# Counts in two bf16 parts in place of inverse counts in three, in the near-row gather of a graph network's tensor-product phase

## What was changed

The near table carries the counts (at least 1) instead of their inverses. Counts are whole numbers, which two bf16 parts hold exactly, so the third part holds the features alone: its matmul moves 16 columns a node instead of 24 and adds into the feature columns of the PSUM rows. The reciprocal of the whole table no longer stands ahead of the store of the node rows; the table for the far gathers takes its reciprocal straight into its staging room. Behind the pick, the copy of the 24 inverse counts of the three near tiles becomes a reciprocal of the 24 counts.

```diff
-        node_parts1 = reuse(3 * BLOCK * ROW1 // 2).bitcast(BF16).rearrange("p (k w) -> p k w", k=3)
+        node_parts1 = reuse(BLOCK * ROW1).bitcast(BF16).rearrange("p (k w) -> p k w", k=2)
+        node_lows1 = reuse(BLOCK * F // 2).bitcast(BF16).rearrange("p (n f) -> p n f", f=F)
...
                         for k in range(3):
-                            mm = pe.matmul(near_rows_ps[ph][s][:, t, 0:end - first, :].rearrange("p a f -> p (a f)"),
-                                           near_one_hot[s][:, g, t * EP:(t + 1) * EP],
-                                           parts_of[:, k, first * f:end * f], start=g == 0 and k == 0, stop=g == 1 and k == 2)
+                            into = near_rows_ps[ph][s][:, t, 0:end - first, :]
+                            if ph == "l1" and k == 2:
+                                mm = pe.matmul(into[:, :, 0:F], near_one_hot[s][:, g, t * EP:(t + 1) * EP],
+                                               node_lows1[0:NEAR_NP, first:end, :], start=False, stop=g == 1)
+                            else:
+                                mm = pe.matmul(into.rearrange("p a f -> p (a f)"), near_one_hot[s][:, g, t * EP:(t + 1) * EP],
+                                               parts_of[:, k, first * f:end * f], start=g == 0 and k == 0, stop=g == 1 and k == 2)
...
-            def split_nodes(source, into, left, event):
+            def split_nodes(source, into, left, event, lows=None):
...
-                link(dve.tensor_tensor(part[2], left, part[1], ALU.subtract), event)
+                if lows is None:
+                    link(dve.tensor_tensor(into[:, 2, :], left, part[1], ALU.subtract), event)
+                else:
+                    features = [v.rearrange("p (n f) -> p n f", f=ROW1)[:, :, 0:F] for v in (left, part[1])]
+                    link(dve.tensor_tensor(lows, features[0], features[1], ALU.subtract), event)
...
                 if ph == "l1":
-                    dve.tensor_copy(near_inverse[:, s, 0:count], rows[:, :, 0, F:ROW1])
+                    dve.reciprocal(near_inverse[:, s, 0:count], rows[:, :, 0, F:ROW1])
...
-            dve.tensor_copy(node_rows1[0:NP, :, 0:F], h[:])
-            link(dve.reciprocal(node_rows1[0:NP, :, F:ROW1], node_rows1[0:NP, :, F:ROW1]), "l1_rows_made")
-            dve.tensor_copy(stage1[:, :, RELATIONS * F:], node_rows1[0:NP, :, F:ROW1]).then_inc(ev("inverse_counts"), 1)
+            link(dve.tensor_copy(node_rows1[0:NP, :, 0:F], h[:]), "l1_rows_made")
+            dve.reciprocal(stage1[:, :, RELATIONS * F:], node_rows1[0:NP, :, F:ROW1]).then_inc(ev("inverse_counts"), 1)
```

More of the change, by code:

```diff
@@ L1372, in _ @@
             pairs_of_ends(dve, l0)
-            def split_nodes(source, into, left, event):
-                part = [into[:, k, :] for k in range(3)]
+            def split_nodes(source, into, left, event, lows=None):
+                part = [into[:, k, :] for k in range(2)]
                 link(dve.tensor_copy(part[0], source))
@@ L1515, in _ @@
             dve.wait_ge(ev("l1_nodes_in"), 16)
-            split_nodes(near_nodes1[0:NEAR_NP], node_parts1[0:NEAR_NP], node_left[:], "l1_parts_ready")
+            split_nodes(near_nodes1[0:NEAR_NP], node_parts1[0:NEAR_NP], node_left[:], "l1_parts_ready", node_lows1[0:NEAR_NP])
             def l1(chunk, pair, s):
```

## The program it belongs to

```python
# second layer
x_j = node_features[col]
m = jnp.einsum('ei,ej,ijh->eh', x_j, edge_attr_e3nn, W_msg_tp) * norm_msg_tp
m = jax.nn.silu(m)
m = m @ W_msg_lin * norm_lin
agg = jax.ops.segment_sum(m, row, num_segments=n_nodes)
...
# third layer, for each edge
cnt = jnp.zeros((num_nodes, NUM_RELATIONS), x.dtype).at[dst, edge_type].add(1.0)
norm = 1.0 / jnp.maximum(cnt[dst, edge_type], 1.0)
agg = jax.ops.segment_sum(msg * norm[:, None], dst, num_segments=num_nodes)
```

## Where the time went without the edit

| | |
|---|---|
| time, median of 3 runs (lowest to highest) | 4507.49 us (4498.54 to 4508.41) |
| the profiled execution: its time, its span | 4501.9 us, 4500.1 us |
| busy share of the span: TensorE, VectorE, ScalarE, GpSimd | 97%, 91%, 72%, 73% |
| 1700 to 1900 us (tensor-product phase): TensorE busy | 200.00 of 200 us, granted clock 1.00 |
| same stretch: VectorE, ScalarE, GpSimd busy | 187.33, 146.96, 149.66 us |
| ScalarE's silu of the far tiles (L1061) | 271 ns each |
| matmuls of the near gather (L832) in the phase | 1800, of 312 and 288 columns |

### Its profile

The page is one execution under the profiler, slowest core; times in us unless marked ns, Lnnn a source line. Parts: engine busy times, 40 slices in busy tenths (PEclk is TensorE's granted clock), DMA queues, the critical chain, the costliest instruction groups (busy, mean ns, idle before and its releaser), DMA issues.

```text
span 4500.1 us, 107824 instructions
## 1 busy us (share of the span) xinstructions
PE 4356.4 (97%) x30591; PEld 3250.0 (72%) x30591; DVE 4096.3 (91%) x11848; ACT 3221.3 (72%) x5358; POOL 3273.1 (73%) x2516
## 2 busy tenths in 40 slices
PE   7999999999998999999999999999999998999998
PEld 5777777777775777777767777777777776666666
DVE  7999999999997999999979999997999998888888
ACT  5777777777774777777757777776777776677777
POOL 6788888888883777777747766765767675777776
PEclk8999999999999999999999999999999999999999
DMA  2111111111112322222211111111111111111111
GB/s 59 28 17 18 18 17 18 17 18 17 18 17 56 84 61 61 61 61 62 61 42 27 28 27 27 28 25 41 28 26 28 27 27 24 31 30 30 30 30 26
DMA packets 339795, 152.11 MB, mean 34 GB/s; under 512 B 250726, under 2 KB 325394, under 8 KB 339754
## 3 DMA queue, kind: packets, MB, share of 16 engines
q0 software_dynamic: 104000, 59.31, 10.3%
q1 hardware_dynamic: 235754, 92.30, 8.2%
HBM read 138.66 MB, written 10.00 MB: 33 GB/s over the span
## 4 chain that ended last, share of the span: by engine, by line
PE 87%; DVE 6%; issue 4%; ACT 1%; DMA 1%; DVEq 0%; another core or an unknown queue 0%; POOL 0%; SPq 0%; POOLq 0%; ACTq 0%
PE acc L664 40%; PE rows_ps L832 17%; PE rows_ps L759 8%; PE bank L759 6%; PE bank L848 5%; PE rows_ps L671 3%; PE eaT_ps L840 3%; PE rows_ps L747 2%; PE rows_ps L668 1%; PE eaT_ps L735 1%; DVE stationary L1325 1%; DVE raw L1349 1%; DVE one_hot L1297 1%; DVE rows_ps L1415 1%; ACT stack L1010 0%
## 5 line engine op out<-in xcount | busy, mean ns | idle before, releaser
L664 PE MATMUL acc<-one_hot,stationary 125*128 125x392 bf16 x12000 | 2334.9, 329 | 51.3 <-DVE stationary L1325 28.4
L648 POOL DMA_INDIRECT gathered<-table_l,row_numbers x1200 | 1598.6, 1332 | 449.8 <-issue 336.9
L664 PEld LDWEIGHTS acc<-one_hot,stationary 125*128 125x128 bf16 x12000 | 1150.8, 99 | 726.0 <-DVE stationary L1325 40.4
L951 ACT ACTIVATE distances<-count_hi,fields 125x392 bf16<-125x392 f16 (+1 forms) x2500 | 1223.1, 558 | 0.0
L1325 DVE TENSOR_TENSOR stationary<-mask,parts 125x1024 bf16<-125x1024 bf16 x1500 | 943.7, 683 | 0.0
L936 ACT CAST mask<-is_lo 125x1024 bf16<-125x1024 f32 x500 | 521.8, 1044 | 485.1 <-issue 293.3
L648 POOL DMA_INDIRECT fields_all<-table_l,row_numbers x500 | 645.8, 1292 | 257.4 <-issue 123.8
L1297 DVE TENSOR_SCALAR one_hot<-count_hi,fields 125x392 bf16<-125x392 f16 x2300 | 738.3, 343 | 13.6 <-issue 13.5
L1415 DVE COPY_PREDICATED rows_ps<-near_bits_now,rows_ps 125x320 f32<-125x320 int8 (+3 forms) x1600 | 580.7, 363 | 181.6 <-PE rows_ps L832 126.7
L648 POOL DMA_INDIRECT gathered<-table_l2a,row_numbers x400 | 511.5, 1279 | 263.3 <-DVE parts L1307 118.8
L648 POOL DMA_INDIRECT gathered<-table_l2b,row_numbers x400 | 511.2, 1278 | 241.3 <-DVE parts L1307 119.3
(11 more groups left out here) (220 smaller groups left out, 4704.0 us busy)
## 6 DMA issues: line engine op xcount, KB each, us to landing
near_key<-near_keys_by_chunk SPq DMA_DIRECT2D x300, 122.1 KB
gathered<-table_l,row_numbers POOLq DMA_INDIRECT x1200
fields<-edge_fields SPq DMA_DIRECT2D x500, 31.2 KB
near_key<-near_keys_by_chunk SPq DMA_DIRECT2D x100, 91.6 KB
fields_all<-table_l,row_numbers POOLq DMA_INDIRECT x500
gathered<-table_l2a,row_numbers POOLq DMA_INDIRECT x400
gathered<-table_l2b,row_numbers POOLq DMA_INDIRECT x400
ea<-in_edge_attr SPq DMA_DIRECT2D x100, 62.5 KB
```

The costliest lines, as they stand in the source:

```text
L648: pool.indirect_dma_start(out=gathered[ph][:, s, t, :], in_=table[ph], out_offset=None, in_offset=bass.IndirectOffsetOnAxis(ap=row_numbers ...
L664: mm = pe.matmul(acc[:, :], stationary[:, s, k, t, :, :].rearrange("p a b -> p (a b)"), one_hot[:, s, t, :], start=first and t == 0 and k ...
L951: ins = act.activation(distances[:, i * n:(i + 1) * n], count_hi[:, 0:n], ACT.Abs, scale=-1.0, bias=fields[:, s, k, t:t + 1].bitcast(F32))
```

## Timing with the edit

About level: a run takes 0.24% less time than it did.

The changed kernel took 4491.85 us (median; 4485.88 to 4503.67), the kernel before, run beside it, 4506.96 us (4497.38 to 4512.15). The ratio is 0.9976, 95% interval 0.9968 to 0.9984: 7 to 14 us less, 0.24%.

The account below looks back on a forecast made before the run. TensorE was taken to bound the tensor-product chunks before and VectorE after, at 8.43 us a chunk. 0.08 us a chunk, 8 us over the phase, plus 2 us at the start made 10 us: 4497 us, between 4479 and 4511.

Parts of the forecast that it names:

- TensorE paces before, and 0.25 us a chunk come off it: Tensor-product chunks: TensorE sets the 8.51 us pace; narrowing 6 of 18 matmuls saves it 0.25 us a chunk, 25 us in all.
- VectorE has 0.2 us of slack a chunk: Between raw sum and cast of the messages, VectorE idles 0.14 and 0.27 us beyond silu and hand-overs, 0.2 us a chunk.
- The reciprocal costs VectorE 0.12 us a chunk: Behind the pick, a 0.30 us reciprocal of 24 counts replaces a 0.18 us copy, making VectorE's shortest chunk 8.43 us.
- 2 us at the start: Start of the tensor-product phase: 1.7 us reciprocal leaves the node rows' store path, first burst shrinks about 0.5 us.
- The strongest way to the other side: Most of the gap ahead of the cast is fixed hand-over, only 0.13 us every second chunk is slack: 8.57 us, about 4511 us.

## Looking back

### Why the prediction was right in its direction, near in its size partly by luck, and what it got wrong

The cause of the gain is the narrower third matmul of the near gather, as far as VectorE can follow it. It takes 100 of 300 columns off 6 of 18 matmuls in each of 100 chunks. With the three parts at full width again, and all else as changed, the kernel took 4505.98 us, ratio 1.0001 (0.9990 to 1.0012) to the kernel before; with the narrow matmul alone it took 4486.62 us, ratio 0.9964 (0.9952 to 0.9975). The changed kernel's ratio is 0.9976 (0.9968 to 0.9984), 11 us by the ratio and 15 us by the medians. The forecast was 10 us, to 4497 us, and 4491.85 us was measured. That the total came so near is partly luck: the price of the reciprocal was set too high by some 0.09 us a chunk, while the saving was counted over all 100 chunks, although VectorE had slack in some 70 of them, and the 2 us of the start did not last.

**TensorE paces before, and 0.25 us a chunk come off it: held.** The burst of 18 matmuls took 2.295 us before, from its start to the start of the next matmul, and 2.045 us in the changed kernel, in every chunk between 1700 and 2100 us. TensorE's own chunk is then an estimated 8.516 - 0.25 = 8.27 us, and the chunk became 8.336 us. TensorE's busy time does not tell who paces: the windows view has it busy for 400.00 of 400 us from 1700 to 2100 in both kernels, although VectorE paces the second. So an engine that is shown busy for all of a stretch can have waited for another there. The Trainium skill (Perfetto Trace Analysis, Tensor Engine Instruction) says why: the end of a matmul in the profile is an estimate from its size and a memory delay, not an observation. The trace agrees: taking 6 more matmuls a chunk away left the steady chunk at 8.344 us, so the full 400 us held waits that the modelled ends covered.

**VectorE has 0.2 us of slack a chunk: held in the steady chunks, not ahead of them.** The forecast read it from the distance of the raw sum and the cast of the messages, less ScalarE's silu and the hand-overs. In the changed kernel that distance fell from 0.71 and 0.84 us to 0.57 and 0.58 us, by 0.20 us on average, and with the narrow matmul and a copy behind the pick the steady chunk is 8.306 us, 0.21 us under the 8.516 us of before. The forecast counted on this slack in all 100 chunks. In the kernel before, the distance was 0.56 to 0.57 us already in chunks 1 to 23 (0.57 us behind the raw sums at 1508.85 and at 1517.32 us), so a shorter burst of matmuls had nothing to give VectorE there.

**The reciprocal costs VectorE 0.12 us a chunk: the step that failed.** Its duration was forecast right, 0.30 us from the 6.2 ns an element of the two longer reciprocals, and measured 0.31 us. But what it adds to the chunk, where 0.12 us was forecast, is 0.03 to 0.04 us: 8.336 us in the changed kernel against 8.306 us with the narrow matmul and a copy, and 8.344 against 8.307 us in the pair of runs without the third part's matmul. Most of the price is taken back by the next two instructions: the multiply took 0.55 us behind the copy and 0.49 us behind the reciprocal, and in every second chunk the product two instructions on starts 0.68 to 0.69 us after either; in the other chunks it starts 0.56 us after the copy and 0.64 us after the reciprocal. On average over both kinds of chunk that makes the 0.03 to 0.04 us. Why the multiply is longer behind the copy was not tested. So VectorE's chunk became 8.336 us, where 8.43 us was forecast; 0.18 us a chunk came through, not 0.08 us, and the steady chunks from 18 to 94 brought 13.7 us, where 6 us would have followed from the forecast's 0.08 us.

**2 us at the start: 3.4 us came, not by the columns, and were given back.** The first raw sum comes 3.4 us earlier after the end of the phase before (42.1 against 45.5 us). But the raw sum of chunk 18 comes at 201.9 us, against 200.0 us in the kernel before: the first 18 chunks took 159.8 us, where they had taken 154.5 us. Across six kernels it came at 199.2 to 202.2 us, with the short start and with the long one alike. Here are the raw sums of chunk 18 in the two timelines of VectorE, before and after:

```profile
1585.61 0.23 DVE L1548 TENSOR_TENSOR raw<-fields_all 125x80 f32<-125x80 f32 x1
```

```profile
1593.82 0.23 DVE L1556 TENSOR_TENSOR raw<-fields_all 125x80 f32<-125x80 f32 x1
```

With the phase before ended at 1385.6 and 1392.0 us, that is 200.0 and 201.9 us. TensorE does not pace these first chunks: without the third part's matmul altogether, the 18 chunks took 157.4 us, and with a copy as well 156.8 us. VectorE had no slack in them, as said above.

The 0.5 us that the forecast gave the first burst of matmuls at the start for its fewer columns is not what shortened the start either. Its length went first of all with the granted clock, told here as its mean over the burst: 4.17 us at 0.60 in the kernel before and 4.26 us at 0.50 (the lower level, 1.2 GHz) with the narrow matmul and the long start, but 2.51 us at 1.00 (2.4 GHz) at full width with the short start, and 2.26 us at 1.00 in the changed kernel, 0.25 us less by the columns. TensorE had idled 4.51, 4.28, 3.02 and 2.88 us ahead of these bursts. Those of the kernel before and of the one with full width and the short start (timelines of TensorE):

```profile
1413.85 4.17 PE L832 MATMUL rows_ps<-fields_all,h1T 125*125 125x312 bf16 x18 [4.51 <-DVE fields_all L1379]
```

```profile
1414.07 2.51 PE L833 MATMUL rows_ps<-fields_all,h1T 125*125 125x312 bf16 x18 [3.02 <-DVE fields_all L1380]
```

The short start does not always bring the higher clock: without the third part's matmul the burst's 12 matmuls took 3.12 us at 0.53, behind 2.61 us of idle time.

What the start gained is gone by chunk 18. In the changed kernel's trace VectorE's wait ahead of the first halving of the near rows cost 3.0 us more over the 18 chunks than in the kernel before, most of it in these two:

```profile
1491.79 0.54 DVE L1424 COPY_PREDICATED rows_ps<-near_bits_now,rows_ps 125x360 f32<-125x360 int8 x1 [0.97 <-remote]
...
1527.47 0.54 DVE L1424 COPY_PREDICATED rows_ps<-near_bits_now,rows_ps 125x360 f32<-125x360 int8 x1 [1.00 <-remote]
```

What ended these waits is not seen in the views, and which part of the lost time would return in another execution is not known. In this stretch the DMA queue also carries 16 broadcast loads of 196 KB (DMA share 0.34, where it is 0.28 later); a test of it was not run. Nor was the shorter start tested alone. The kernel with the full-width third part, which has the short start and the reciprocal behind the pick, gains nothing: 4505.98 us, and its phase lasts 898 us, as in the kernel before.

**The strongest way to the other side, that most of the gap ahead of the cast can't shrink: refuted.** It asked for 8.57 us a chunk, and 8.336 us was measured; the gap shrank by the 0.20 us that was called slack.

### What to carry to other kernels

When two engines run almost level, what a cheaper matmul brings is the second engine's slack, and that slack can be read from the one gap in its program: the distance of the instruction before it and the one behind it, less the other engine's work between them. Price an instruction that is swapped for a longer one by the start of the instructions that follow it, two or three on, not by the difference in duration: here 0.125 us of duration were 0.03 to 0.04 us of time. Count the slack only over the chunks in which the gap is there: one stretch of a phase need not stand for all of it. And where the busy share says 100%, test the pace by taking more work off that engine: if the period does not move, it was not the pace.

### What the runs showed of the hardware that was not expected

A VectorE multiply of 125 x 384 elements took 547 ns behind a copy of 24 elements (182 ns) and 494 ns behind a reciprocal of the same 24 (307 ns), the same in each of the six traces. From 32 to 256 elements a reciprocal grew by 6.2 ns an element (353 and 1744 ns). The copy of 24 elements let the next instruction start 0.100 us after its own start, the reciprocal 0.225 us. The Trainium skill (Vector Engine (DVE) Microarchitecture Reference, 5.2 Measured stream behaviour on trn2) gives about 75 ns an instruction and 1.04 ns a column, measured on longer streams, by which the copy's would be an estimated 100 ns. The trace agrees. In every second chunk the step behind the multiply is 0.05 us longer with a reciprocal (0.46 against 0.41 us) and 0.12 us longer with a copy (0.58 against 0.46 us); the kernel's loop turns once in two chunks, which would fit, but that was not tested.
